# Attention heads put in place by transfers instead of transposes on TensorE, in a token-embedding, attention and mixture-of-experts kernel

## The chip, the cores and the metric

The kernel runs on one core of one Trainium2 chip. The metric is the device time of one execution in microseconds. Three executions of the kernel before took 4377.68, 4379.1 and 4381.44 us; their median is 4379.1 us.

## What is computed

For 16 sequences of 1024 tokens with 256 channels:

```python
h = take(weight.T, tokens) + bias                      # embedding
x = layernorm(h)
q, k, v = split(x @ w_qkv.T + b_qkv)                   # 16 heads of 16 channels
attn = softmax(q @ k.T * 16 ** -0.5)
h = h + concat_heads(attn @ v) @ w_out.T + b_out
y = layernorm(h)
probs = sigmoid(y @ gate_w.T)                          # 16 experts, the best 2 per token
# every expert takes its first 2560 tokens in order; gelu(x w1) w2, weighted, added to h
```

All of it is float32 in and out. The change touches only the path from `attn @ v` to `@ w_out.T`.

## The kernel before

**Two parts.** `attention_and_routing` handles embedding, attention, gate and the sending of rows to the experts' slots, and takes the first three quarters of the time. `experts` handles the two products of the experts. The change is in the first part alone.

**Windows and steps.** The first part runs windows w = -1 to 16, one batch (sequence) each, of 128 steps t (`WIN`). A window has four groups of 32 steps (`STEPS`); a group is one unit of four heads. Every engine has its own program with the same loop over t, and meets the others at semaphores only. In a step, TensorE makes two blocks of scores for the softmax (L840, stack of 50 rows, less the maximum), two blocks of scores from which only the maximum is wanted (L833; these are 42 steps ahead, `LEAD`), and the product of probabilities with v (L866). ScalarE takes the exponential of the first kind of block (L553), VectorE the row maximum of the second (L679). Each kind has a ring of three banks of PSUM, so that TensorE is at most three blocks ahead of its reader. The text calls an even step with the odd one behind it a pair; a window has 64.

**Small work.** A table `SMALL` (L69) gives each even step at most one piece of small work for TensorE, written out by hand in the constants of L49 to L57: the q and k projections (`qk`, 16 steps), v (8), turns of normalised rows (`x_turn`, `x2_turn`, 4 each), the turn of the maxima (`max_turn`, 4), the turn of the heads' outputs (`o_turn`, 8), the turn of the divided heads (`on_turn`, 4), the output projection (`out`, 8), the gate (2) and the ranks (1). All of it goes through one bank, `m_ps`. The step after, ScalarE or VectorE empties it (`empty_small`). Where an even step has no small work, the product with v is done in two halves of 256 columns, one in each step (L853).

**The path of the heads.** The four heads of a unit come out of L866 by channel: in `o_ps`, head h has its 16 output channels at partitions 32h to 32h+15 and, from a column of ones in v, the softmax sum at partition 32h+16. ScalarE copies the 128x512 block to `oT` at steps 18 and 2 of a group (L535, `O_AT`), a half `nh` of the tokens each time. `o_turn` (L743) transposes it in four pieces; VectorE takes the reciprocal of the sums (L655) and multiplies (L659) into `o_n`, by token. When the four units of a batch are done, `on_turn` (L767, steps 10 to 16) transposes `o_n` back, ScalarE copies it to `turned` (L511), and `out` (L776, from step 26) multiplies by `w_out`.

**Other queues.** SyncE issues its transfers in the order of its program. At step 8 of a group (`QK_AT` + 8, in the last group step 108) it waits for the two GpSimd subtractions of L412 and issues twelve transfers of 128 KB that build the stacks of q and k (L337, L340); TensorE waits for them at step 22 of the group (L823; step 118 for the last). At step 25 it issues the maxima (L345), which TensorE needs at the next group's step 0. In windows 0 and 1 it also issues 80 transfers of 516 KB that clear the experts' slots (L327), two in five steps. At step 78 it stores 1 MB of `h2` (L349). GpSimd gathers the next batch's embedding rows (L418, 8 indirect transfers at steps 2 to 11), adds biases (L423, L436), normalises (L391), splits the maxima (L398, L400, from step 23 of a group, for `max_turn` at step 24), and sends rows to the slots: `SEND_AT` (L463), 8 indirect transfers for the first choice and 8 for the second; before the second 8 it waits until the first 8 have landed (L460). VectorE chooses the experts (`choose_experts`, L581) in nine steps from two behind the gate, and gives slots (`give_slots`, L614) behind the ranks.

## Time and profile before

| | before |
|---|---|
| three runs | 4377.68, 4379.1, 4381.44 us |
| profiled execution | 4382.09 us |
| its span | 4380.4 us |
| PE busy | 4235.6 us, 97% |
| VectorE busy | 3429.6 us, 78% |
| ScalarE busy | 2977.7 us, 68% |
| GpSimd busy | 1623.4 us, 37% |
| mean granted TensorE clock | 0.98 |

The profile is of one execution. Busy shares are over the whole span, and TensorE's matmuls are pipelined, so that its busy share says little of what a piece of work costs. That is read from start to start: how much later the next matmul starts because of it. A line such as L679 is a line of the kernel's source; "a <- b" behind a group names what ended most of the idle time ahead of it. The first 3310 us are the windows 0 to 15 with their lead; then comes a short tail, then the experts until the end.

### The profile page before, as it was taken

How to read it: one execution, taken by the hardware profiler on the slowest of the kernel's cores; microseconds unless marked ns; L12 is line 12 of the kernel's file. 1: busy time of each engine (PE TensorE's matmuls, PEld its weight loads, DVE VectorE, ACT ScalarE, POOL GpSimd, SP SyncE). 2: the span in 40 equal slices, each digit the busy share in tenths (PEclk: the TensorE clock that was granted, in tenths of full speed). 3: DMA queues.
4: the chain of work that ended last, by engine and by line, in shares of the span. 5: the costliest groups of instructions: out<-in, count | busy, mean ns of one | idle time of the engine just before them, and what ended most of it. 6: DMA issues, size and time to landing. Idle time of an engine off the chain costs nothing. (4 is left out here: it accounts for less than half of the span.)

```text
span 4380.4 us, 73920 instructions
## 1 busy us (share of the span) xinstructions
PE 4235.6 (97%) x27340; PEld 2198.1 (50%) x27340; DVE 3429.6 (78%) x6626; ACT 2977.7 (68%) x5618; POOL 1623.4 (37%) x1352
## 2 busy tenths in 40 slices
PE   6999999999999999999999999999994999999998
PEld 2334343433333343434333333434332899999997
DVE  6888989898998898998989988898972554555543
ACT  0777877777877878787778778787883444444443
POOL 2212423332423424233324233242213455555555
PEclk6999999999999999999999999999997999999999
DMA  3777323232322233222323222332211556565564
GB/s 56 180 167 162 70 40 60 40 57 42 45 40 40 45 46 54 40 41 40 45 42 48 40 40 42 45 56 41 31 26 44 90 107 108 106 109 97 107 112 63
DMA packets 223990, 291.74 MB, mean 67 GB/s; under 512 B 36880, under 2 KB 189200, under 8 KB 223632
## 3 DMA queue, kind: packets, MB, share of 16 engines
q1 hardware_dynamic: 158544, 221.28, 27.4%
q0 software_dynamic: 64512, 64.16, 10.6%
q8 instruction: 218, 3.57, 0.4%
q10 hardware_dynamic: 576, 1.57, 0.3%
q14 instruction: 140, 1.15, 0.1%
HBM read 77.24 MB, written 135.33 MB: 49 GB/s over the span
## 5 line engine op out<-in xcount | busy, mean ns | idle before, releaser
L679 DVE TENSOR_REDUCE half_max<-s_ps 128x1 f32<-128x512 f32 x4096 | 2596.9, 684 | 334.9 <-PE s_ps L833 329.3
L553 ACT ACTIVATE probs<-s_ps 128x512 f32<-128x512 f32 x4096 | 2215.1, 599 | 608.2 <-PE s_ps L840 579.3
L833 PE MATMUL s_ps<-k_stack,q_stack 48*128 48x512 f32 x4096 | 1538.7, 457 | 32.1 <-DMA q_stack<-qk_part 15.2
L840 PE MATMUL s_ps<-q_stack,k_stack 50*128 50x512 f32 x4096 | 1526.0, 450 | 11.6 <-DMA k_stack<-qk_part 10.6
L840 PEld LDWEIGHTS s_ps<-q_stack,k_stack 50*128 50x128 f32 x4096 | 644.3, 185 | 1187.5 <-ACT probs L553 938.0
L866 PE MATMUL o_ps<-probs,v_sb 128*32 128x512 f32 (+1 forms) x8920 | 1112.5, 571 | 0.5 <-ACT probs L553 0.5
L973 POOL DMA_INDIRECT out_rows<-y,token_of x320 | 522.2, 1632 | 472.8 <-DVE y L1053 215.4
L833 PEld LDWEIGHTS s_ps<-k_stack,q_stack 48*128 48x128 f32 x4096 | 634.4, 187 | 103.7 <-DVE half_max L679 76.8
L412 POOL TENSOR_TENSOR qk_part<-qk_full,qk_part 128x512 fp32r<-128x512 f32 x128 | 164.2, 1283 | 1175.7 <-ACT qk_part L492 1175.3
L1018 ACT ACTIVATE hid_full<-hid_ps 128x512 f32<-128x512 f32 x320 | 191.6, 599 | 543.7 <-PE hid_ps L1093 543.7
L1105 PE MATMUL y_ps<-w,hid 128*128 128x256 f32 x3840 | 479.6, 285 | 0.0
L1105 PEld LDWEIGHTS y_ps<-w,hid 128*128 128x128 f32 x3840 | 465.3, 192 | 0.1
L1093 PE MATMUL hid_ps<-rowsT,w 128*128 128x512 f32 x1920 | 455.0, 393 | 5.1 <-DVE rowsT L1040 5.1
L1062 DVE TENSOR_TENSOR hid<-hid_full,hid 128x512 fp32r<-128x512 f32 x320 | 218.9, 692 | 257.8 <-ACT hid L1019 257.8
L1093 PEld LDWEIGHTS hid_ps<-rowsT,w 128*128 128x128 f32 x1920 | 358.4, 190 | 77.4 <-issue 3.0
L866 PEld LDWEIGHTS o_ps<-probs,v_sb 128*32 128x32 f32 x8920 | 175.6, 108 | 386.6 <-issue 213.2
L464 POOL DMA_INDIRECT slot_rows<-xn,slot_at x256 | 253.2, 989 | 296.3 <-DVE xn L638 194.5
L752 PE MATMUL m_ps<-xnT,wqk 128*128 128x512 f32 x500 | 284.0, 650 | 0.1
L1053 DVE TENSOR_TENSOR y<-y_ps,weight_of 128x512 f32<-128x512 f32 x160 | 110.7, 692 | 200.5 <-PE y_ps L1105 190.8
L1019 ACT ACTIVATE hid<-hid_ps 128x512 fp32r<-128x512 f32 x320 | 189.9, 593 | 0.0
L398 POOL CAST max_part<-row_max 128x32 fp32r<-128x32 f32 x64 | 13.4, 210 | 357.0 <-DVE row_max L685 357.0
L391 POOL TENSOR_SCALAR xn<-h,mv,rstd 128x256 f32<-128x256 f32 x120 | 145.2, 1223 | 1.6
(137 smaller groups left out, 2904.9 us busy)
## 6 DMA issues: line engine op xcount, KB each, us to landing
q_stack<-qk_part SPq DMA_DIRECT2D x384, 128.0 KB, 6.0
k_stack<-qk_part SPq DMA_DIRECT2D x372, 128.0 KB, 6.4
slot_rows<-empty SPq DMA_DIRECT2D x80, 516.0 KB, 9.7
rows<-slot_rows SPq DMA_DIRECT2D x80, 516.0 KB, 4.5
out_rows<-h SPq DMA_DIRECT2D x16, 1024.0 KB, 9.9
w_raw<-in_w SPq DMA_DIRECT2D x32, 512.0 KB, 6.1
out_rows<-y,token_of POOLq DMA_INDIRECT x320, 3.8
slot_rows<-xn,slot_at POOLq DMA_INDIRECT x256, 2.1
```

The lines of the kernel that those rows point to most:

```text
L464: pool.indirect_dma_start(dram["slots"], bass.IndirectOffsetOnAxis(ap=slot_at[:, n, k:k + 1], axis=0), xn2[:, n, :], None, bounds_check=SL ...
L553: act.activation(probs[(t // 2) % 2][:, 2 * hp + i, :], s2_ps[:, ((w * WIN + t) * 2 + i) % RING, :], ACT.Exp, scale=HD ** -0.5).then_inc(e ...
L679: dve.tensor_reduce(half_max[u % 2][:, at, step % 2:step % 2 + 1], s1_ps[:, (u * SC + step * 2 + i) % RING, :], AX.X, ALU.max).then_inc(s1 ...
L752: last = pe.matmul(ps[:, :], wqk[:, c, gb, :], xnT[:, c, 512 * half:512 * half + 512], start=(c == 0), stop=(c == CC - 1))
L833: pe.matmul(s1_ps[:, block % RING, :], q_stack[gb][at:at + KQ, pair * N + n * P:pair * N + n * P + P], k_stack[gb][at:at + KQ, cols:cols + ...
L840: pe.matmul(s2_ps[:, block % RING, :], k_stack[g][at:at + KS, hp * N + mt * P:hp * N + mt * P + P], q_stack[g][at:at + KS, cols:cols + 512 ...
L866: last = pe.matmul(o_ps[32 * hh:32 * hh + 32, cols], v_sb[:, g, mt, hh, :], probs[lp % 2][:, hh, cols], start=(mt == 0), stop=(mt == NT - 1))
L973: pool.indirect_dma_start(dram["out_rows"], bass.IndirectOffsetOnAxis(ap=token_of[:, k % TE, n:n + 1], axis=0), y[k % 2][:, n, :], None, c ...
L1018: act.activation(hid_full[k % 2][:, f, :], hid_ps[:, f, 0:ST], ACT.Gelu).then_inc(gelu_s, 1)
L1062: dve.tensor_tensor(hid[k % 2][LO][:, f, :], hid_full[k % 2][:, f, :], hid[k % 2][HI][:, f, :].bitcast(F32), ALU.subtract).then_inc(hid_lo, 1)
L1093: last = pe.matmul(hid_ps[:, f, 0:ST], w1[e_par][a][:, c, f * P:(f + 1) * P], rowsT[par][b][:, c, :], start=((c, a, b) == terms[0]), stop= ...
L1105: last = pe.matmul(y_ps[:, q, (n % 2) * C:(n % 2) * C + C], hid[par][a][:, f, n * P:(n + 1) * P], w2[e_par][b][:, f, :], start=((f, a, b) ...
```

## The change

`oT` is not transposed any more. For each half of a unit SyncE issues, one step behind the copy (`HEADS_AFTER`), four transfers of 16 partitions x 512 that place the heads' channels in `heads`, and one that lays the 4 x 512 sums out as 64 x 32 in `sums`. Four steps behind the copy VectorE takes the reciprocal of 64 x 32. Five behind, SyncE writes it to DRAM, and seven behind, reads it back spread over the 16 channels of each head, 64 x 512, into `inverse_wide`. Twelve behind, once in two units and for each half, GpSimd multiplies `heads` and `inverse_wide` (128 x 512) into `turned`, by channel, which is what `out` reads. `o_turn`, `on_turn`, ScalarE's copy of the latter and VectorE's multiply go. `x2_turn` gets a tile of its own (`x2T`). The ones in v now fill columns 16 to 31. The small work is laid out anew: the output projection moves from steps 26 to 76 to steps 8 to 28, `x2_turn` from 86 on to 58 on, the gate from 96 to 82, the ranks from 110 to 96, the sends from 116 to 102 and from 126 to 110, the last q and k projection from 100 to 98; the store of `h2` from 78 to 30. Steps 16, 40, 52, 86, 90 to 94, and 106 to 118, 122 to 126 have no small work then: 17 even steps, where 5 had none.

```diff
@@ -46,24 +46,25 @@
 S1_ROWS = (1, 0)
-QK_AT = (0, 32, 64, 100)
-OT_AT = (8, 40, 72, 108)
-ON_AT = (10, 12, 14, 16)
-V_AT = ((18, 22, 42, 44), (78, 80, 82, 112))
+QK_AT = (0, 32, 64, 98)
+OUT_AT = (8, 10, 12, 14, 18, 20, 26, 28)
+V_AT = ((22, 30, 42, 44), (74, 76, 78, 80))
 X_AT = (46, 48, 50, 54)
-OUT_AT = (26, 28, 30, 58, 60, 62, 74, 76)
-X2_AT = (86, 90, 92, 94)
-GATE_AT, RANK_AT = (96, 98), 110
-OT0_AT, MAX_AT = 20, 24
+X2_AT = (58, 60, 62, 72)
+GATE_AT, RANK_AT = (82, 84), 96
+MAX_AT = 24
 GATHER_AT = (2, 3, 5, 6, 7, 9, 10, 11)
 EMB_AT = 15
 STAT1_AT = (22, 23, 32, 33, 34, 35, 36, 37, 38)
-LN1_AT, LN2_AT = 40, 80
-LN1_ROWS_AT, LN2_ROWS_AT = (40, 41, 42, 43, 44, 45, 46, 47), (80, 81, 82, 83, 84, 85, 88, 89)
+LN1_AT, LN2_AT = 40, 48
+LN1_ROWS_AT, LN2_ROWS_AT = (40, 41, 42, 43, 44, 45, 46, 47), (48, 49, 50, 51, 52, 53, 57, 58)
 HOLD_AT, BASE_AT = 92, 95
+
+
 O_AT = (18, 2)
-SEND_AT = (116, 126)
+HEADS_AFTER, INVERT_AFTER, KEEP_AFTER, SPREAD_AFTER, DIVIDE_AFTER = 1, 4, 5, 7, 12
+SEND_AT = (102, 110)
@@ -77,10 +78,7 @@
     for g in range(G):
         for i in range(4):
             put(QK_AT[g] + 2 * i, "qk", g + 2, i)
-        put(OT_AT[g], "o_turn", g - 1, 1)
-        put(g * STEPS + OT0_AT, "o_turn", g, 0)
         put(g * STEPS + MAX_AT, "max_turn", g + 1, 0)
-        put(ON_AT[g], "on_turn", -4, g)
         put(X_AT[g], "x_turn", 4, g)
         put(X2_AT[g], "x2_turn", -4, g)
         for i in range(2):
@@ -156,11 +159,16 @@
         max_rows = sb("max_rows", [2 * HG * NT, P])
         probs = [sb(f"probs{i}", [P, HG, 512]) for i in range(2)]
         oT = sb("oT", [P, 2, 512])
-        rsum = sb("rsum", [P, 2, 4 * HG])
-        o_n = sb("o_n", [P, NT, C])
+        heads = sb("heads", [P, 2, 512])
+        sums = sb("sums", [HG * HD, 32])
+        inverse = sb("inverse", [HG * HD, 32])
+        inverse_wide = sb("inverse_wide", [P, 2, 512])
+        x2T = sb("x2T", [P, CC, N])
         turned = sb("turned", [P, CC, N])
         base = sb("base", [P, NT, C])
         h2 = sb("h2", [P, NT, C])
+
+        b_v_wide = h2[:, 0, :].rearrange("p (c n) -> p c n", c=CC)
         stat2 = sb("stat2", [P, NT, 6])
         mv2 = sb("mv2", [P, NT, 2])
         rstd2 = sb("rstd2", [P, NT])
@@ -263,8 +271,8 @@
             name, lu, part = work
             u, b = w * G + lu, w + lu // G
             return {
-                "o_turn": (on_s, u * 2 + part + 1), "qk": (qk_out, u * 2 + part // 2 + 1), "v": (v_s, u * 2 + part + 1),
-                "max_turn": (max_rows_s, u + 1), "on_turn": (onT_s, b * 4 + part + 1), "out": (h2_s, b * NT + part + 1),
+                "qk": (qk_out, u * 2 + part // 2 + 1), "v": (v_s, u * 2 + part + 1),
+                "max_turn": (max_rows_s, u + 1), "out": (h2_s, b * NT + part + 1),
                 "x_turn": (xT_s, b * 4 + part + 1), "x2_turn": (x2T_s, b * 4 + part + 1), "gate": (gate_s if part else gate_t_s, b + 1),
                 "rank": (picked_s, b * 2 + 2),
             }[name]
@@ -344,6 +352,28 @@
                             for r in range(PAIR):
                                 sp.dma_start(q_stack[(g + 1) % G][HALF * r + KQ:HALF * r + KS, :].bitcast(F32),
                                              max_rows[32 * r:32 * r + 32, :]).then_inc(max_in[(g + 1) % G], 16)
+                        for lu, nh in halves_of_heads(t, HEADS_AFTER):
+                            if here(flags, lu):
+
+                                i = (w * G + lu) * 2 + nh
+                                wait(sp, oT_s, i + 1)
+                                wait(sp, wide_in, 16 * i)
+                                wait(sp, on_s, w * G + lu // 2 * 2 - 1 + nh)
+                                wait(sp, heads_in, 16 * HG * i)
+                                for h in range(HG):
+                                    at = 64 * (lu % 2) + HD * h
+                                    sp.dma_start(heads[at:at + HD, nh, :], oT[32 * h:32 * h + HD, nh, :]).then_inc(heads_in, 16)
+                                sp.dma_start(sums[:, :], oT[HD:P:32, nh, :]).then_inc(sums_in, 16)
+                        for lu, nh in halves_of_heads(t, KEEP_AFTER):
+                            if here(flags, lu):
+                                wait(sp, inverse_s, (w * G + lu) * 2 + nh + 1)
+                                sp.dma_start(dram["inverse"].rearrange("(p n) -> p n", n=32), inverse[:, :]).then_inc(inverse_out, 16)
+                        for lu, nh in halves_of_heads(t, SPREAD_AFTER):
+                            if here(flags, lu):
+                                wait(sp, inverse_out, 16 * ((w * G + lu) * 2 + nh + 1))
+                                at = 64 * (lu % 2)
+                                sp.dma_start(inverse_wide[at:at + 64, nh, :],
+                                             dram["inverse"].rearrange("(h n) -> h n", h=HG).unsqueeze(1).broadcast_to((HG, HD, 512))).then_inc(wide_in, 16)
                         if t == OUT_AT[-1] + 2 and prv:
                             wait(sp, h2_s, w * NT)
                             sp.dma_start(dram["out"][w - 1], h2[:, :, :]).then_inc(h2_st, 16)
@@ -372,11 +402,8 @@
                 pool.affine_select(out=before_bf[:, :], in_=ones_bf[:, :], compare_op=ALU.is_gt, fill=0.0, base=0,
                                    pattern=[[1, P]], channel_multiplier=-1).then_inc(consts, 1)
                 for g in range(G):
-                    pool.memset(v_sb[:, g, :, :, HD:32], 0.0).then_inc(v_init, 1)
-                pool.wait_ge(v_init, G)
-                for g in range(G):
-
-                    pool.memset(v_sb[:, g, :, :, HD:HD + 1], 1.0).then_inc(consts, 1)
+
+                    pool.memset(v_sb[:, g, :, :, HD:32], 1.0).then_inc(consts, 1)
                 pool.wait_ge(consts, CONSTS)
                 pool.wait_ge(loads, 16 * LOADS)
@@ -422,6 +449,16 @@
                                 wait(pool, emb_in[n], (w + 2) * 16)
                             pool.tensor_tensor(emb[:, :, :], emb[:, :, :], b_tok[:, :].unsqueeze(1).broadcast_to((P, NT, C)),
                                                ALU.add).then_inc(emb_b, NT)
+                        for lu, nh in halves_of_heads(t, DIVIDE_AFTER):
+                            if here(flags, lu) and lu % 2 == 1:
+
+                                i, b = (w * G + lu) * 2 + nh, w + lu // G
+                                wait(pool, heads_in, 16 * HG * (i + 1))
+                                wait(pool, wide_in, 16 * (i + 1))
+                                if lu % G == 1:
+                                    wait(pool, out_mm, (b - 1) * NT + 4 * nh + 4)
+                                pool.tensor_tensor(turned[:, lu % G // 2, 512 * nh:512 * nh + 512], heads[:, nh, :], inverse_wide[:, nh, :],
+                                                   ALU.mult).then_inc(on_s, 1)
                         if t == HOLD_AT and cur:
@@ -500,11 +537,10 @@
                         act.wait_ge(max_turn, u + 1)
                         wait(act, max_in[g_before], (b_before + 1) * 16 * PAIR)
                         act.activation(max_rows[:, :], ps[0:2 * HG * NT, 0:P], ACT.Copy).then_inc(max_rows_s, 1)
-                    elif name in ("x_turn", "on_turn", "x2_turn"):
+                    elif name in ("x_turn", "x2_turn"):
                         came, went, dst, free, n = {
                             "x_turn": (x_turn, xT_s, xnT, v_turn, b * NT),
-                            "on_turn": (on_turn, onT_s, turned, gate_mm, b),
-                            "x2_turn": (x2_turn, x2T_s, turned, out_mm, b * NT + NT),
+                            "x2_turn": (x2_turn, x2T_s, x2T, gate_mm, b),
                         }[name]
                         act.wait_ge(came, b * 4 + part + 1)
                         wait(act, free, n)
@@ -531,7 +567,8 @@
                                 u = w * G + lu
                                 act.wait_ge(av_s, u * NT * 2 + nh * NT + NT)
-                                wait(act, o_turn, (u - 1) * 2 + nh + 1)
+                                wait(act, heads_in, 16 * HG * ((u - 1) * 2 + nh + 1))
+                                wait(act, sums_in, 16 * ((u - 1) * 2 + nh + 1))
                                 act.activation(oT[:, nh, :], o_ps[:, :], ACT.Copy).then_inc(oT_s, 1)
                         empty_small(t, w, flags)
                         if w < 0 and t == QK_AT[g] + 8 and here(flags, g + 2):
@@ -648,16 +685,7 @@
                     name, lu, part = work
                     u, b, gb = w * G + lu, w + lu // G, lu % G
                     ps = bank(w, t - 1)
-                    if name == "o_turn":
-                        dve.wait_ge(o_turn, u * 2 + part + 1)
-                        heads = ps[:, :].rearrange("p (n h d) -> p n h d", n=4, h=HG)
-                        sums = rsum[:, part, :].rearrange("p (n h) -> p n h", n=4)
-                        then(dve.reciprocal(sums, heads[:, :, :, HD]), rsum_s, u * 2 + part + 1)
-                        if gb == 0:
-                            wait(dve, on_turn, b * 4)
-                        dst = o_n[:, 4 * part:4 * part + 4, 64 * gb:64 * gb + 64].rearrange("p n (h d) -> p n h d", h=HG)
-                        dve.tensor_tensor(dst, heads[:, :, :, 0:HD], sums.unsqueeze(3).broadcast_to((P, 4, HG, HD)), ALU.mult).then_inc(on_s, 1)
-                    elif name == "out":
+                    if name == "out":
                         dve.wait_ge(out_mm, b * NT + part + 1)
                         dve.wait_ge(held_s, b + 1)
                         dve.tensor_tensor(h2[:, part, :], ps[:, 0:C], h2[:, part, :], ALU.add).then_inc(h2_s, 1)
@@ -683,6 +711,10 @@
                             dve.wait_ge(s1_max, (u + 1) * SC)
                             wait(dve, parts_s, u * 2)
                             dve.tensor_reduce(row_max[:, :], half_max[u % 2][:, :, :], AX.X, ALU.max).then_inc(row_max_s, 1)
+                        for lu_heads, nh in halves_of_heads(t, INVERT_AFTER):
+                            if here(flags, lu_heads):
+                                dve.wait_ge(sums_in, 16 * ((w * G + lu_heads) * 2 + nh + 1))
+                                dve.reciprocal(inverse[:, :], sums[:, :]).then_inc(inverse_s, 1)
                         if prv and (t - 3 in OUT_AT or t == OUT_AT[-1] + 4):
                             n = OUT_AT.index(t - 3) if t - 3 in OUT_AT else NT
                             wait(dve, h2_s, (w - 1) * NT + min(n + 1, NT))
@@ -740,12 +772,7 @@
                 def do_small(work, w, ps):
                     name, lu, part = work
                     u, b, gb = w * G + lu, w + lu // G, lu % G
-                    if name == "o_turn":
-                        pe.wait_ge(oT_s, u * 2 + part + 1)
-                        for n in range(4):
-                            last = pe.transpose(ps[:, n * P:(n + 1) * P], oT[:, part, n * P:(n + 1) * P], ident[:, :])
-                        last.then_inc(o_turn, 1)
-                    elif name == "qk":
+                    if name == "qk":
                         half, c = part // 2, part % 2
                         if c == 0:
                             pe.wait_ge(xT_s, b * 4 + 2 * half + 2)
@@ -774,7 +798,7 @@
                         pe.wait_ge(xn2_s, b * NT + 2 * part + 2)
                         turn4(ps, xn2, part, x2_turn)
                     elif name == "out":
-                        pe.wait_ge(onT_s, b * 4 + part // 2 + 1)
+                        pe.wait_ge(on_s, b * G + G - 2 + part // 4 + 1)
                         for c in range(CC):
                             last = pe.matmul(ps[:, 0:C], turned[:, c, part * P:part * P + P], wo[:, c, :],
                                              start=(c == 0), stop=(c == CC - 1))
@@ -808,7 +832,7 @@
                 def window(w, flags):
                     prv, cur, nxt = flags
-                    before = ("max_turn", 0, 0) if cur else ("o_turn", -1, 0) if prv else None
+                    before = ("max_turn", 0, 0) if cur else ("rank", -2 * G, 0) if prv else None
                     users = {}
                     if w == 0:
```

## Rows read from the trace of the kernel before

**Rows 1.** The page, costliest groups: xcount | busy us, mean ns | idle before, releaser.
```profile
L679 DVE TENSOR_REDUCE half_max<-s_ps 128x1 f32<-128x512 f32 x4096 | 2596.9, 684 | 334.9 <-PE s_ps L833 329.3
L833 PE MATMUL s_ps<-k_stack,q_stack 48*128 48x512 f32 x4096 | 1538.7, 457 | 32.1 <-DMA q_stack<-qk_part 15.2
```
**Rows 2.** Busy time by engine in window 6 (stretch in us, then its length).
```profile
1315.42:1516.57 201.15, 199.96 (x1299) 79.54 (x1295) 181.45 (x365) 159.57 (x307) 69.93 (x64) 1.00 0.29 44
```
**Rows 3.** Timeline of PE: start us, us, line, operation, xcount.
```profile
1602.38 0.49 PE L840 MATMUL s_ps<-q_stack,k_stack 50*128 50x512 f32 x1
...
1603.04 0.66 PE L736 MATMUL m_ps<-ident,xn 128*128 128x128 f32 x4
...
1605.28 0.50 PE L840 MATMUL s_ps<-q_stack,k_stack 50*128 50x512 f32 x1
...
1608.03 0.50 PE L840 MATMUL s_ps<-q_stack,k_stack 50*128 50x512 f32 x1
...
1611.43 0.50 PE L840 MATMUL s_ps<-q_stack,k_stack 50*128 50x512 f32 x1
```
**Rows 4.** The same timeline at steps 118 and 120 of window 6.
```profile
1503.89 0.50 PE L840 MATMUL s_ps<-q_stack,k_stack 50*128 50x512 f32 x1 [0.58 <-DMA k_stack<-qk_part]
...
1506.37 0.49 PE L840 MATMUL s_ps<-q_stack,k_stack 50*128 50x512 f32 x1
```
**Rows 5.** Timeline of DVE where the experts are chosen.
```profile
1475.72 0.22 DVE L587 TENSOR_SCALAR gate_p<-gate_e 128x128 f32<-128x128 f32 x1
...
1487.93 0.83 DVE L607 TENSOR_TENSOR hot<-expert_iota,sel 128x128 f32<-128x128 f32 x1
1488.68 1.28 DVE L679 TENSOR_REDUCE half_max<-s_ps 128x1 f32<-128x512 f32 x2
```
**Rows 6.** Groups by line and shape, 1500 to 2500 us (about 5 windows).
```profile
L412 POOL TENSOR_TENSOR qk_part<-qk_full,qk_part 128x512 fp32r<-128x512 f32 x40 | 51.4, 1284 | 359.2 <-ACT qk_part L492 359.1
...
L569 DVE BATCH_NORM_STATS2 stat<-h 128x6 f32<-128x256 f32 x40 | 16.7, 417 | 0.0
...
L655 DVE RECIPROCAL rsum<-m_ps 128x16 f32<-128x16 f32 x40 | 9.9, 248 | 0.0
```
**Rows 7.** SyncE's stack transfers at step 108 of window 6: timeline, first and last of twelve.
```profile
1488.64 0.59 SPq L337 DMA_DIRECT2D q_stack<-qk_part  x1
...
1495.61 0.59 SPq L340 DMA_DIRECT2D k_stack<-qk_part  x1
```
**Rows 8.** The six transfers of L340 among them, issue to landing.
```profile
DMA to landing us min/median/max: 3.8/6.2/8.2
```
**Rows 9.** Gathers L418 at 1324 to 1331 us, no stack transfer under way.
```profile
DMA to landing us min/median/max: 2.7/2.8/2.8
```
**Rows 10.** Four gathers L418, 1331 to 1337 us, beside the stack transfers.
```profile
DMA to landing us min/median/max: 2.7/5.2/7.1
```
**Rows 11.** Timeline of POOL: the last first-choice send, the first two second-choice sends.
```profile
1512.09 0.98 POOL L464 DMA_INDIRECT slot_rows<-xn,slot_at  x1 [0.30 <-issue]
...
1515.47 0.99 POOL L464 DMA_INDIRECT slot_rows<-xn,slot_at  x1 [0.78 <-POOL xn L461]
1516.77 0.98 POOL L464 DMA_INDIRECT slot_rows<-xn,slot_at  x1 [0.30 <-issue]
```
**Rows 12.** Timeline of ACT in window 6, which starts at 1315.42.
```profile
1318.95 0.60 ACT L535 ACTIVATE oT<-o_ps 128x512 f32<-128x512 f32 x1 [0.18 <-PE o_ps L866]
```
**Rows 13.** The same timeline, second half of q and k.
```profile
1328.00 0.68 ACT L492 ACTIVATE qk_part<-m_ps,b_qk 128x512 fp32r<-128x512 f32 x1
```
**Rows 14.** Seven clearing transfers L327 behind a stack, 187 to 197 us.
```profile
L327 SPq DMA_DIRECT2D slot_rows<-empty x7: 578/851/3116, 187.1 to 195.1; - x7
...
DMA to landing us min/median/max: 9.0/11.9/12.9
```
**Rows 15.** Timeline of the tail: the last copy of heads, the first output product behind it.
```profile
3312.45 0.60 ACT L535 ACTIVATE oT<-o_ps 128x512 f32<-128x512 f32 x1 [1.19 <-PE o_ps L866]
...
3316.43 0.81 PE L779 MATMUL s_ps<-wo,turned 128*128 128x256 f32 x3
```

More of the change, by code:

```diff
@@ L95, with halves_of_heads @@
 SMALL = table_of_small_work()
+def halves_of_heads(t, after):
+    return [((t - after) // STEPS - nh, nh) for nh in range(2) if (t - after) % STEPS == O_AT[nh]]
 def small_work(t):
@@ L766, in do_small @@
                                      ident[:, :]).then_inc(max_turn, 1)
-                    elif name == "on_turn":
-                        pe.wait_ge(on_s, b * G * 2 + G * 2)
-                        turn4(ps, o_n, part, on_turn)
                     elif name == "x_turn":
@@ L787, in do_small @@
                                 for i in range(4):
-                                    last = pe.matmul(ps[32 * i:32 * i + 32, 0:2 * P], gw[:, c, :], turned[:, c, 2 * P * i:2 * P * i + 2 * P],
+                                    last = pe.matmul(ps[32 * i:32 * i + 32, 0:2 * P], gw[:, c, :], x2T[:, c, 2 * P * i:2 * P * i + 2 * P],
                                                      start=(c == 0), stop=(c == CC - 1))
@@ L1133, in lm_tower @@
     slots = nc.dram_tensor("slot_rows", (SLOTS, ROW), F32).ap()
+    inverse = nc.dram_tensor("inverse_sums", (HG * 512,), F32).ap()
     dram = {
```

15 lines of the change are left out of this document (7 added, 8 removed).

## The prediction

> **What bounds the kernel now.** I read the page's costliest groups first [rows 1]. VectorE's maxima wait for TensorE for 334.9 us in all; TensorE's L833 waits 32.1 us, and half of that is for a transfer. So through the attention part TensorE sets the pace, and VectorE is close behind it. Then one full window [rows 2]: 201.15 us, with PE busy in 199.96 and DVE in 181.45. The PE timeline prices small work from pair to pair [rows 3]: a pair with four 128x128 transposes takes 2.90 us (1602.38 to 1605.28), one with a single transpose 2.75, one with an output product 3.40. Pairs with q and k or with v are within 0.02 of the last in the same view. A pair with no small work takes 2.48 us [rows 4]. That is the real value of an empty slot: 0.43 us less than with a turn, although the transposes fill 0.66 us, since without small work the product with v is done in halves.
>
> VectorE's floor is close. A reduction is busy 684 ns [rows 1], but two back to back take 1.28 us together [rows 5], so each costs 0.60, and four take 2.40 us a pair. An empty pair has 0.08 us left for anything else on VectorE.
>
> **The change, part by part.** I sum for one full window; windows 1 to 14 are alike.
>
> *Turns removed.* Twelve pairs fall from 2.91 to 2.48: -5.2 us. As a check, the 64 pairs of before: 16 of 3.39, 8 of 3.42, 8 of 3.40, 20 of 2.91, 4 of 2.75, gate 6.1, ranks 2.8, 5 of 2.48, is 199.3. The window takes 201.15 [rows 2]. Of the 1.8 between them 0.6 is a wait for the stack at step 118 [rows 4], and 1.2 is VectorE. The same sum for the new table, with 8 turns and 17 empty pairs, is 194.1.
>
> *VectorE's other work, moved onto empty pairs.* It loses a reciprocal and a multiply in eight pairs and gets a reciprocal of 32 elements; 16 elements take 248 ns [rows 6], and I take 0.3. That fits anywhere but where work is dense. The choice of experts runs from 1475.72 to 1488.68 [rows 5]: 12.96 us with 14 reductions of 0.60 in it, so 4.6 us of its own, 0.55 of which is L607 waiting (0.83 against 0.28 for its twin) while GpSimd ran L412. Before, this fell on q and k pairs of 3.39 us with 1.0 to spare; now it falls on steps 86 to 95, four empty pairs and one of 2.75. VectorE needs 12.0 + 4.2 + 0.4 = 16.6 us there, TensorE 12.7: +3.9. With three blocks of ring nothing of it is given back later. At steps 16 and 22 statistics (417 ns each [rows 6]) meet short pairs: +0.8. Together 4.7 in place of 1.2.
>
> *The stack at step 118.* Twelve transfers leave SyncE in 7.6 us [rows 7] and the last lands 8.2 us after its issue [rows 8]: 15.2 us from the first, at 1503.84, just as step 118 starts [rows 4]. They now start at step 107 instead of 108.9, but the eleven steps up to 118 are all empty, 1.24 us each: 13.7 us. TensorE waits 1.5 us.
>
> *The sends.* Eight first-choice sends now leave from step 102.7, one per 1.28 us [rows 11]. The last four run beside the stack. Gathers of the same 128 rows land in 2.8 us when alone [rows 9] and in up to 7.1 beside a stack, later ones later [rows 10]; alone, a send's wait before the second eight makes the gap 1512.09 to 1515.47, 3.4 us [rows 11]. With the stack's start as zero the eighth send leaves at 3.8 and lands, like the gathers, near 11; the second eight leave from 12 to 21. Only behind them in GpSimd's program stands the split of the maxima (step 119), done at 22.7, while `max_turn` (step 120) asks for it at 15.3 + 2.5 + 0.7 = 18.5. TensorE waits 4.2 us. If the sends land as if alone, the split is done by 18 and the wait is nothing.
>
> *The inverse sums for the output product.* The last half of a batch must be in `turned` for the fifth `out`, behind the scores of step 18, at 30.4 us of the window. `oT` is done at 4.1 [rows 12]; the sums are back by 9; VectorE inverts at 12; the write leaves at 12.4 and lands by 15. Then SyncE reaches step 8: q and k are split once ScalarE is done at 13.3 [rows 13] and GpSimd 1.3 later [rows 6], at 14.6. Twelve stack transfers go first. The spread leaves at 22.3 and lands behind them: 14.6 + 15.2 + 1.1 (one more 128 KB at the stack's pace) = 30.9. GpSimd multiplies in 1.3 [rows 6], at 32.3: 1.9 us late. Bounds: nothing, if the spread doesn't queue behind the stack; 4.0, if it moves slower. I take 2.5.
> The Trainium skill, DMA: Bandwidth & Descriptors, section Why a DMA increments its semaphore by 16 and not by 1, says that a transfer runs on the largest number of engines up to 16 that divides the outer dimension of both sides. For the spread (4 heads against 64 partitions) that would be four engines. By it the sum would hold the upper bound, 4.0, in place of 2.5, which is 21 us more over 14 windows. No row here shows a transfer of this shape.
>
> *Costed at nothing.* SyncE has 56 more transfers per window of 0.6 us [rows 7]: 34 us, on 34 us of stacks; it idles otherwise. Four GpSimd products of 1.3 us lie in its idle time. Sums are back 5.2 us behind `oT` (four issues and a landing of 2.8 [rows 9]), and VectorE asks at 6.0 at the earliest. ScalarE loses four copies. If the 5.2 is short, each us costs TensorE nearly one.
>
> Sum per window: 194.1 + 4.7 + 1.5 + 4.2 + 2.5 = 207.0, against 201.15: +5.9, in 14 windows +82.
>
> *Windows 0 and 1.* Clearing transfers fill SyncE's queue. Seven behind a stack land up to 12.9 us after issue [rows 14], 14 us after the stack's last, 2.0 each. Now `heads` and `sums` of each unit's first half are issued behind a stack and three to five of these, 15.2 + 1.1 + 6 to 10 + 1.2 us after the stack's start; VectorE asks 15 to 22 us after it. I work out 6.5 us of stall for four units in window 0 (26) and 2.5 and 4.5 in window 1 (7). Window 0 gains seven turns (-3). The bounds are 0 and 45.
>
> *Tail.* From `oT` to the first product it is 4.0 us [rows 15]; the new way is five issues, three transfers one after the other, a reciprocal and a multiply, about 11. Half is hidden by the first four products: +5. Window 15: -2.
>
> Total: 82 + 26 + 7 - 3 + 5 - 2 = +115. Against the profiled execution's 4382.1 that is 4497, and against the median, 3.0 us lower, 4494.
>
> **Rivals.**
>
> *The sends land unhindered*: everything but the wait at 120, -59: 4435. Sends alone land a little sooner than gathers. Against it, rows 10.
>
> *Only the dense VectorE stretch, the stack and windows 0 and 1 cost*: 194.1 + 4.7 + 1.5 is 200.3, -0.9 a window: -12 + 30 + 3 = +21, 4400.
>
> *Faster.* If transfers of 2 KB pieces get through beside the stack and the clearing (spread in place before 29 us, sums in 6 us everywhere), TensorE waits nowhere: 194.1 + 4.7 = 198.8, -2.3 a window, -32, windows 0 and 15 -5, tail +5: about 4347. The spread's landing at 29 us of the window is where it tips. For it: SyncE's queue is idle two thirds of the time. Against: tails of 8.2 us in rows 8, with TensorE pinned to the last one in rows 4.
>
> *A lock on VectorE.* L607 took 0.83 us until GpSimd's L412 was over [rows 5]. GpSimd adds the biases (L436, four times the columns of L412, so an estimated 5 us) right behind the split of step 87, so it may meet the choice of experts: up to 4.6 us a window, +64: 4558. By my times it ends just ahead of the first two-input operation of step 91.
> The Trainium skill, SBUF: State Buffer, section SBUF: two separate sides, calls the pair of ports that the two share an exclusive lock for the whole instruction. By that rule, the trace's 0.83 us agrees.
>
> **How the numbers follow.** Forecast 0.42, sends unhindered 0.22, only the small costs 0.11, faster 0.17, lock 0.08. A measurement of this kernel tells about 0.2%, 9 us, from no change. Faster takes 0.17, same 0.05 out of the small costs, slower the rest, 0.78. The range leaves out the deeper half of the faster case and what lies beyond the lock: 4360 to 4560.
>
> **What would show it.** In a full window of the changed profile: no transposes of `oT`; idle time of PE ahead of L833 or L840 at step 118 by a stack transfer; idle time ahead of `max_turn` by GpSimd, with sends right ahead of L400; idle time ahead of the fifth `out` by GpSimd's multiply, which itself waited for the spread; pairs of about 3.3 us between steps 86 and 95 with DVE full. In windows 0 and 1, DVE idle before the new reciprocal by a transfer. A full window under 201 us would prove the forecast wrong. So would a spread that lands before the stack's last transfer, or a multiply that nobody waits for.

## The result and the profile after

The changed kernel takes 4605.7 us (four runs, 4603.04 to 4611.67) against 4380.3 us for the kernel before on the same chip: 1.0516 times as long, 95% interval 1.0497 to 1.0534. The profiled execution has a span of 4609.9 us, 229.5 more than before. The direction was forecast, the size was not: the forecast was 4494, the range ended at 4560.

Two lines of the page of the changed kernel answer to [rows 1]; ahead of them is the line of TensorE's granted clock (tenths of full speed, in 40 slices):

```profile
PEclk6999999999999999999899999999998799999999
...
L707 DVE TENSOR_REDUCE half_max<-s_ps 128x1 f32<-128x512 f32 x4096 | 2599.9, 683 | 512.3 <-PE s_ps L857 499.1
...
L857 PE MATMUL s_ps<-k_stack,q_stack 48*128 48x512 f32 x4096 | 1616.3, 475 | 77.3 <-DVE half_max L707 57.7
```

The maxima are the same work (2599.9 against 2596.9 us busy) but now wait 499.1 us for TensorE, 170 more than before. TensorE still sets the pace, and it is slower. The mean granted clock fell from 0.98 to 0.94.

From here on, the time of a window or a pair is taken from PE's timeline, from the start of its first score matmul to that of the next window or pair. Windows 0 to 15 of the changed kernel take 212.9, 222.5, then 210.8 to 219.3 (mean of windows 2 to 14: 215.2), and 188.0 us; before it was 197.0, 201.3, a mean of 201.2, and 183.1. Of the 229.5 us, 182 lie in the thirteen windows 2 to 14 (14.0 each), 16 and 21 in windows 0 and 1, 5 in window 15, 7 behind the last window, and the first window starts 2 us earlier.

TensorE's waits between 700 and 3300 us, which is about twelve windows. The columns are the sum in us, how often, and the longest:

```profile
PE m_ps L792 <- POOL max_part L427: 41.8, 12, 4.8
PE m_ps L803 <- POOL turned L460: 34.5, 12, 3.7
PE s_ps L857 <- DVE half_max L707: 29.3, 67, 0.9
PE s_ps L864 <- DMA k_stack<-qk_part: 19.2, 12, 1.9
```

These are the waits of the forecast, once in each window: the turn of the maxima waits 3.5 us for GpSimd's split (forecast 4.2), the fifth output product 2.9 us for GpSimd's multiply (forecast 2.5), step 118 waits 1.6 us for the stack (forecast 1.5), and VectorE stops TensorE in short pieces. The places and the sizes are nearly right. The windows are not: 215.2 instead of 207.0.

The rest is in the rows by stretch (us; length; busy time of PE, PEld, DVE, ACT and POOL; granted clock; DMA share; GB/s). The first row is a whole window, the others lie in the same window:

```profile
1405.63:1624.10 218.47, 206.83 (x1331) 78.66 (x1327) 180.66 (x357) 158.13 (x303) 74.99 (x68) 0.93 0.31 50
1440.04:1450.28 10.24, 10.24 (x37) 3.56 (x36) 5.33 (x11) 3.44 (x7) 3.30 (x1) 0.50 0.03 7
1556.10:1569.70 13.60, 13.30 (x72) 4.00 (x70) 10.99 (x41) 6.75 (x14) 4.18 (x1) 0.50 0.03 12
1610.70:1617.50 6.80, 4.65 (x21) 1.49 (x25) 1.68 (x3) 1.72 (x4) 1.61 (x4) 0.50 0.07 15
```

Window 6 of before was granted 1.00 throughout [rows 2]. Here three stretches run at 0.50, the lower of the two levels, 1.2 instead of 2.4 GHz. The first and the third go with one of the long waits, the second with the short waits for VectorE in the choice of experts. The PE timeline around the first and the third:

```profile
1435.48 0.49 PE L864 MATMUL s_ps<-q_stack,k_stack 50*128 50x512 f32 x1
...
1438.99 1.10 PE L803 MATMUL m_ps<-wo,turned 128*128 128x256 f32 x4 [2.78 <-POOL turned L460]
...
1440.03 0.79 PE L864 MATMUL s_ps<-q_stack,k_stack 50*128 50x512 f32 x1
1441.18 1.94 PE L890 MATMUL o_ps<-probs,v_sb 128*32 128x512 f32 x8
1443.04 0.79 PE L864 MATMUL s_ps<-q_stack,k_stack 50*128 50x512 f32 x1
...
1612.85 0.45 PE L792 MATMUL m_ps<-ident,max_part 128*128 128x128 f32 x1 [4.82 <-POOL max_part L427]
```

A score matmul takes 0.79 instead of 0.49 us behind the wait, and the product with v 1.94 instead of 1.06 us. In the stretch from 1440 to 1450 TensorE is busy for 10.24 of 10.24 us: nothing waits there, and it is slow all the same. Over windows 2 to 14 the clock is at half for 23.9 us per window, and before it never was.

### The profile page after: what moved, and what is told of

The parts are those of the page before. It is cut to its first block and busy times, and to the rows that moved or that the text cites. A ratio compares the mean times of both kernels' runs of the same rounds, so it can differ in the third digit from the quotient of the medians.

```text
span 4609.9 us, 75673 instructions
## 1 busy us (share of the span) xinstructions
PE 4311.5 (94%) x27820; PEld 2174.0 (47%) x27820; DVE 3410.0 (74%) x6498; ACT 2958.1 (64%) x5554; POOL 1704.1 (37%) x1412
## 5 line engine op out<-in xcount | busy, mean ns | idle before, releaser
L707 DVE TENSOR_REDUCE half_max<-s_ps 128x1 f32<-128x512 f32 x4096 | 2599.9, 683 | 512.3 <-PE s_ps L857 499.1
L857 PE MATMUL s_ps<-k_stack,q_stack 48*128 48x512 f32 x4096 | 1616.3, 475 | 77.3 <-DVE half_max L707 57.7
L864 PE MATMUL s_ps<-q_stack,k_stack 50*128 50x512 f32 x4096 | 1597.8, 469 | 24.8 <-DMA k_stack<-qk_part 23.4
L864 PEld LDWEIGHTS s_ps<-q_stack,k_stack 50*128 50x128 f32 x4096 | 662.7, 193 | 1240.4 <-ACT probs L590 907.0
L890 PE MATMUL o_ps<-probs,v_sb 128*32 128x512 f32 (+1 forms) x10168 | 1217.1, 553 | 0.4 <-ACT probs L590 0.4
L857 PEld LDWEIGHTS s_ps<-k_stack,q_stack 48*128 48x128 f32 x4096 | 652.5, 195 | 164.0 <-DVE half_max L707 142.5
L890 PEld LDWEIGHTS o_ps<-probs,v_sb 128*32 128x32 f32 x10168 | 205.7, 111 | 476.9 <-issue 296.5
L1086 DVE TENSOR_TENSOR hid<-hid_full,hid 128x512 fp32r<-128x512 f32 x320 | 218.8, 691 | 257.8 <-ACT hid L1043 257.8
L460 POOL TENSOR_TENSOR turned<-heads,inverse_wide 128x512 f32<-128x512 f32 x64 | 81.7, 1277 | 693.0 <-DMA inverse_wide<-inverse_sums 364.7
L1077 DVE TENSOR_TENSOR y<-y_ps,weight_of 128x512 f32<-128x512 f32 x160 | 110.7, 692 | 200.2 <-PE y_ps L1129 188.4
L803 PE MATMUL m_ps<-wo,turned 128*128 128x256 f32 x488 | 144.4, 420 | 51.7 <-POOL turned L460 51.7
```

Source lines behind the costliest of these rows:

```text
L707: dve.tensor_reduce(half_max[u % 2][:, at, step % 2:step % 2 + 1], s1_ps[:, (u * SC + step * 2 + i) % RING, :], AX.X, ALU.max).then_inc(s1 ...
L857: pe.matmul(s1_ps[:, block % RING, :], q_stack[gb][at:at + KQ, pair * N + n * P:pair * N + n * P + P], k_stack[gb][at:at + KQ, cols:cols + ...
L864: pe.matmul(s2_ps[:, block % RING, :], k_stack[g][at:at + KS, hp * N + mt * P:hp * N + mt * P + P], q_stack[g][at:at + KS, cols:cols + 512 ...
L890: last = pe.matmul(o_ps[32 * hh:32 * hh + 32, cols], v_sb[:, g, mt, hh, :], probs[lp % 2][:, hh, cols], start=(mt == 0), stop=(mt == NT - 1))
L1086: dve.tensor_tensor(hid[k % 2][LO][:, f, :], hid_full[k % 2][:, f, :], hid[k % 2][HI][:, f, :].bitcast(F32), ALU.subtract).then_inc(hid_lo, 1)
```

## Experiments

The first three move parts of the new table and leave the transfers as they are. The next two put a wait into the kernel before, to test the clock; the one behind them goes back to the changed kernel. The last two look at windows 0 and 1. Times of windows are from one profiled execution each. Each ratio is to the kernel before on the same chip, with its 95% interval.

**The second sends behind the split of the maxima.**

```diff
-SEND_AT = (102, 110)
+SEND_AT = (102, 120)
```

> The changed kernel, with the second eight sends moved from steps 110 to 117 to steps 120 to 127, behind the split of the maxima (step 119). A full window took 215.2 us, against 207.0 forecast. Theory (waits, and a lower TensorE clock behind each wait): the pair at step 120 falls from 7.57 us to about 2.8 and those at 122 to 126 lose another 1.8, so a window falls by 6.6 to about 208.6 and the time by 14 x 6.6 = 92 us, to about 4514; the stretch at half clock after step 120 is gone. Rival (the wait alone costs, the clock is low for another reason): the three pairs behind 120 stay long, the window falls by 4.8 at most, the time by 67 us, to 4539. Second rival (another wait takes its place, as GpSimd's multiply of step 126 now stands behind the sends): less than 30 us.

4550.6 us, ratio 1.0381 (1.0349 to 1.0414): 55 us less than the changed kernel. The wait at step 120 is gone: that pair takes 3.71 us instead of 7.57, and the three behind it 2.78, 2.62 and 2.55 instead of 3.55, 2.90 and 2.76. The window gets 5.0 us shorter (210.2) where a wait of 3.5 went, and the half clock loses 5.8 us of its 23.9. The sends in front of the split are the cause of this wait. The gain is smaller than the theory of the clock had it (92 us), and by the total it is even under the rival's 67 (by the window it is 5.0, against the rival's 4.8 at most). The clock still falls behind the other stops, and window 0 came out 8 us longer here, with 48.9 us at half clock in place of 32.3. This run alone doesn't decide for the clock.

**The spread ahead of the stack in SyncE's queue.**

```diff
-... KEEP_AFTER, SPREAD_AFTER, DIVIDE_AFTER = 1, 4, 5, 7, 12
+... KEEP_AFTER, SPREAD_AFTER, DIVIDE_AFTER = 1, 4, 5, 5, 12
```

> The changed kernel, with the spread of the inverse sums issued at step 7 in place of 9, so in front of the twelve stack transfers. Theory (the spread queues behind the stack in SyncE's queue): GpSimd's multiply no longer waits, the pair at step 18 falls from 7.74 us to 3.39 and those at 20 to 24 lose about 0.8, the window falls by 5.2, the time by 73 us, to about 4533. Rival (the spread is slow of itself, because it runs on few engines): it then lands some us later than a 128 KB stack transfer would, but still before step 14; the stack behind it gets later by as much, and part of the gain goes to the wait at step 118 only if the last group is touched, which it isn't, as its spread was already in front. Then the gain is the same 73 us and the landing time alone tells. If the wait at 18 has another cause, nothing changes.

4558.8 us, ratio 1.0413 (1.0389 to 1.0437): 47 us less. SyncE's timeline of the changed kernel, first and last stack transfer with the spread behind them:

```profile
1420.34 0.61 SPq L345 DMA_DIRECT2D q_stack<-qk_part  x1
...
1427.37 0.59 SPq L348 DMA_DIRECT2D k_stack<-qk_part  x1
1428.00 0.57 SPq L375 DMA_DIRECT2D inverse_wide<-inverse_sums  x1
```

And of this experiment:

```profile
1414.40 0.61 SPq L375 DMA_DIRECT2D inverse_wide<-inverse_sums  x1
1415.12 0.62 SPq L345 DMA_DIRECT2D q_stack<-qk_part  x1
```

With the spread in front, the pair at step 18 takes 3.39 us instead of 7.74, and L803 waits for L460 no more. The window gets 4.1 us shorter where a wait of 2.9 went, again less than expected (73 us in all), as the half clock still lasts 20.5 us. So the queue position was the cause, not the transfer's own duration.

**Both, and the choice of experts back beside longer pairs.** The gate moves from steps 82 and 84 to 94 and 96, the ranks to 108, the sends to 114 and 124.

```diff
-GATE_AT, RANK_AT = (82, 84), 96
+GATE_AT, RANK_AT = (94, 96), 108
-SEND_AT = (102, 110)
+SEND_AT = (114, 124)
-... SPREAD_AFTER, DIVIDE_AFTER = 1, 4, 5, 7, 12
+... SPREAD_AFTER, DIVIDE_AFTER = 1, 4, 5, 5, 12
```

> The changed kernel with three repairs: the spread in front of the stack; the gate at steps 94 and 96 and the ranks at 108, so that the choice of experts falls on the q and k pairs again; the sends at 114 and 124. Theory (the four places explain the whole loss in full windows): a window is 194.1 + 0.8 for three pairs that run without halves + 0.8 for statistics + 1.2 for the choice + 2 for the stack = about 199, the clock stays at its higher level in windows 2 to 14, and the time is 4605.7 less 14 x 16 = about 4380, the same as the kernel before within 15 us. Rival (the turns were worth nothing, or the transfers themselves cost TensorE time): a window over 203 us, time over 4430.

4369.8 us, ratio 0.9974 (0.9963 to 0.9986): 236 us less than the changed kernel, with every transfer and every multiply of the new path still there. One window, in the columns of above:

```profile
1328.80:1526.50 197.70, 195.76 (x1323) 75.82 (x1319) 178.62 (x357) 158.08 (x303) 75.32 (x69) 1.00 0.35 56
```

The clock is back at 1.00 (in twelve of the windows 2 to 14; one has 6.8 us at half clock and takes 200.2) and the window takes 197.8 us, 3.4 less than before. That is what the removed turns are worth here, net of the 3.7 us by which the window still exceeds the bare sum of 194.1. TensorE's waits from 700 to 3200 us are 76 for VectorE, none over 0.4 us, and one of 1.2 us for a stack: none is for a transfer or a multiply of the new path. The loss in the full windows lay in the table.

**A wait put into the kernel before.** Six spare GpSimd copies of 128x896 in front of the split of the maxima. They feed nothing: outputs, transfers and small work are those of before.

```diff
+if t == 119 and prv and nxt:
+    for i in range(6):
+        wait(pool, spare_s, (w - 1) * 6 + i + 1)
+        pool.tensor_copy(spare[:, 0, :], spare[:, 1, :]).then_inc(spare_s, 1)
```

> The kernel before, with six needless copies of 128 x 896 on GpSimd (about 0.83 us each) in front of the split of the maxima at step 119, in windows 1 to 14. TensorE then waits at step 120 for some 4.5 us, once per window, and nothing else differs. Theory (a wait of this length lowers the clock behind it): a window grows by more than the wait, by 6 to 7 us, 90 us in all, and the pairs at 122 and 124 are longer than 2.48 us at a granted clock of 0.5. Rival (a wait costs just itself): 4.5 us a window, 63 us in all.

4525.0 us, ratio 1.0334 (1.0316 to 1.0352): +143 us, 10.2 in each of the 14 windows (9.7 in windows 2 to 14 of the profiled execution), for a wait of 3.8 us, more than I had expected of the clock too (6 to 7). Its timeline of PE at step 120, then three stretches with the granted clock:

```profile
1567.67 0.45 PE L772 MATMUL m_ps<-ident,max_part 128*128 128x128 f32 x1 [3.76 <-POOL max_part L403]
1569.19 1.93 PE L873 MATMUL o_ps<-probs,v_sb 128*32 128x512 f32 x8
1571.06 0.79 PE L847 MATMUL s_ps<-q_stack,k_stack 50*128 50x512 f32 x1
1573.91 0.50 PE L847 MATMUL s_ps<-q_stack,k_stack 50*128 50x512 f32 x1
```

```profile
1353.50:1374.00 20.50, 19.52 (x93) 6.09 (x93) 10.30 (x16) 8.96 (x17) 14.37 (x18) 0.50 0.03 2
1540.00:1565.00 25.00, 22.73 (x159) 9.10 (x159) 24.49 (x61) 19.18 (x36) 8.06 (x8) 1.00 0.52 64
1565.10:1571.90 6.80, 4.23 (x17) 1.38 (x17) 1.29 (x2) 1.36 (x3) 5.28 (x8) 0.50 0.04 6
```

The clock is at 1.00 until the wait, falls within it, and stays down for 6.8 us in this window and 20.5 in the one before; in most it is 17.1. The window with this short stretch takes 208.0 us and those with the long ones 211.7, with the same wait in both (3.76 here, 3.86 in the one before). This is the experiment that settles the cause: one wait costs its own 3.8 us and about 6 more at half clock, with nothing else of the change in the kernel.

The half clock lasts 15.2 us per window (mean of windows 2 to 14). The runs show 9.7 us less the wait of 3.8, which is 5.9 us, so the measured price is 0.39 us for each us at half clock. The Trainium skill, TensorE: Matmul & The Clock Gate, section HAM oscillation, prices the cold penalty as half of the time spent at the lower rate. By that rule it would be an estimated 7.6 us, and the measured 5.9 decides. That not all of the work in such a stretch waits for the array may explain the difference; no run tests it.

**The same with three copies.**

```diff
-    for i in range(6):
+    for i in range(3):
```

> The kernel before with three needless copies on GpSimd in place of six (b1_one_wait_5us: wait of 5.1 us, 10 us per window). TensorE waits some 2.2 us at step 120. Theory (any wait of some us lowers the clock): 14 x 4 = 56 us. Rival (only a long wait lowers it): 2.2 us per window, 31 us in all, no stretch at half clock.

4393.2 us, ratio 1.0029 (1.002 to 1.0039). I had expected a wait of some 2 us, but the split had slack ahead of it: TensorE's waits of this kind sum to 9.6 us in 13 times, 0.74 each. (The 5.1 us in the expectation is by how much the pair at step 120 grew in the run before, 2.78 to 7.84 us; the wait in it was 3.8.) The clock stays at 1.00 in windows 2 to 14, which take 202.0 on the average. So a single wait of 0.7 us is cheap, and the theory that any wait of some us lowers the clock was not put to the test here.

**The choice of experts left where the change put it**, the two other causes removed.

```diff
-SEND_AT = (102, 110)
+SEND_AT = (102, 120)
-... SPREAD_AFTER, DIVIDE_AFTER = 1, 4, 5, 7, 12
+... SPREAD_AFTER, DIVIDE_AFTER = 1, 4, 5, 5, 12
```

> The changed kernel with two of the three repairs, the spread in front of the stack and the second sends at 120, while the gate stays at 82 and the choice of experts on empty steps. It prices that place. Theory: the two repairs gave 4.1 and 5.0 us per window one by one, so a window is 215.2 - 9.1 = 206.1, time about 4605.7 - 14 x 9.1 - 5 = 4474, and the stretch 86 to 96 keeps 6 us over its bare sum, 3.9 of it VectorE's work and the rest TensorE at half clock. Rival (once the other waits are gone the clock holds in this stretch too): the stretch costs 4 us only, a window is 203 to 204, time about 4440.

4469.7 us, ratio 1.0199 (1.0182 to 1.0216), windows of 204.8 us, 6.8 more than with the gate moved. This is nearer to the theory (206.1, 4474) than to the rival (203 to 204, 4440). The six pairs from step 86 to 96 take 21.6 us where bare ones take 15.5 (four of 2.48, 2.75 and 2.8). The half clock still lasts 12.6 us per window. Its waits between 700 and 3200 us:

```profile
PE s_ps L857 <- DVE half_max L707: 29.8, 71, 0.9
PE s_ps L864 <- DMA k_stack<-qk_part: 21.0, 13, 2.1
```

No wait for VectorE is over 0.94 us, and the clock falls all the same in the choice of experts, in twelve of the windows 2 to 14; in window 8, with the same wait of 0.94 us, it does not. Behind the waits for the stack at step 118, of 1.3 to 2.1 us, it falls in six of the thirteen, for 6.8 us and once for 10.2. With 6.8 us at half clock the five pairs from step 118 on take 15.4 us, against 12.9 in the windows where it held. So waits of this length lower the clock in some windows and not in others. In window 6 of the changed kernel it fell at 1556.1, with nothing ahead of it but short waits for VectorE, of which this one in PE's timeline is the longest:

```profile
1555.02 0.49 PE L857 MATMUL s_ps<-k_stack,q_stack 48*128 48x512 f32 x1 [0.93 <-DVE half_max L707]
```

A wait of 0.88 to 0.93 us stands at this place in each of the windows 2 to 14, and in five of them the clock did not fall.

The parts now sum up. Removed singly, the two long waits gave 4.1 and 5.0 us a window, both together 10.4 (215.2 to 204.8), and moving the choice of experts, which puts work on the steps ahead of the stack too, gives the other 6.8 (to 198.0).

**Windows 0 and 1: the clearing transfers issued by GpSimd**, on top of the third experiment.

```diff
-sp.dma_start(dram["slots_t"][...], empty[:, :, :]).then_inc(zeroed, 16)
+pool.dma_start(dram["slots_t"][...], empty[:, :, :]).then_inc(zeroed, 16)
```

> a3_all_three (4369.8 us; full windows 197.8 us, but windows 0 and 1 213.3 and 211.1), with the 80 clearing transfers and the spare one issued by GpSimd's queue in place of SyncE's, at the same steps. Theory (heads and sums wait behind the clearing in SyncE's own queue): sums arrive in time, windows 0 and 1 fall by some 10 us each, the time by 15 to 25 us, to about 4350. Rival (the transfer engines are simply full, whatever the queue): windows 0 and 1 stay at 211 to 213 or the stacks get late in place of the sums.

4360.6 us, ratio 0.9947 (0.993 to 0.9963), 9 us less than the third experiment, where 15 to 25 were expected. Windows 0 and 1 take 219.1 and 209.5 us in the profiled execution, the slowest of the four, where the third had 213.3 and 211.1: no gain to see there, and the 9 us have no cause yet. Window 0 spent 48.7 us at half clock, against 32.1 in the third. VectorE's waits for the sums did go down, from 24.7 to 5.5 us in these two windows, but the stacks got late in their place, as the rival had it. TensorE waits for them, between 105 and 530 us (0.9 us in the third experiment):

```profile
PE s_ps L863 <- DMA k_stack<-qk_part: 7.8, 3, 6.4
```

**The clearing transfers placed between the others**, in SyncE's queue and also on top of the third experiment: 28 before window 0 and the rest in steps where no stack and no heads are due.

```diff
+steps = [-127] * CLEAR_FIRST[0] + [-55] * CLEAR_FIRST[1] + [s for s in range(2 * WIN) if s % STEPS in (4, 5, 26, 27, 28, 29, 30, 31) and s not in (WIN + 30, WIN + 31, WIN + 4)]
...
+for n in CLEAR_AT.get(w * WIN + t, ()):
+    sp.dma_start(dram["slots_t"][n], empty[:, :, :]).then_inc(zeroed, 16)
```

> a3_all_three with the clearing transfers still in SyncE's queue, but issued where nothing urgent follows for 10 us: 12 at the start, 16 behind the first stack of the lead, and in windows 0 and 1 at steps 4, 5 and 26 to 31 of a group. Theory (order in the queue): no wait for sums in windows 0 and 1, each near 198 to 202, the time 20 to 28 us below 4369.8, about 4345, if the lead stays as long as it is. Rival (full engines): the lead gets longer by 10 us or more as its loads share with the clearing, and the gain is below 15 us. Against the kernel before (4381.8) theory says a ratio of 0.992.

4333.9 us (4332.06 to 4336.55), ratio 0.989 (0.9873 to 0.9906): the fastest version, 1.1% under the kernel before, and more than the 20 to 28 us expected. Window 0 of it:

```profile
115.70:304.30 188.60, 185.86 (x1343) 70.44 (x1341) 166.78 (x285) 154.63 (x295) 44.19 (x38) 0.99 0.59 127
```

Windows 0 and 1 take 188.6 and 198.9 us, 37 less than in the third experiment; the first window starts 4.8 us later in return. The two had 8.3 us at half clock in place of 49.2, so part of the 37 is the clock's.

## Why the forecast was off, step by step

**What bounds the kernel: right.** TensorE sets the pace, VectorE is close. In the six pairs of the choice of experts and behind the statistics VectorE stopped TensorE, as forecast.

**The bare sum of the pairs: close.** I left out 0.8 us: pairs at steps 16, 112 and 114 take 2.74 instead of 2.48 us. They have no small work, but a neighbour with some, and the product with v changes between halves and whole.

**VectorE's other work: right; the clock came on top of it.** The stretch of steps 86 to 96 took 6.6 us more than bare pairs on the average, forecast 3.9. Pairs 86 to 94 take 2.47, 5.06, 3.75, 3.97 and 3.39 us, where I had looked for 3.3 each. With the two long waits gone it was still 6.1 us. The windows of the changed kernel part VectorE from the clock. In five of the thirteen (5, 7, 10, 12 and 14) the clock stayed at 1.00 in these six pairs; the first row below is such a window, the second is window 6 (columns as above):

```profile
1337.39:1356.65 19.26, 17.12 (x143) 6.34 (x139) 18.87 (x62) 13.72 (x26) 6.99 (x4) 1.00 0.03 10
1551.12:1573.87 22.75, 21.52 (x143) 7.27 (x139) 19.52 (x63) 13.37 (x26) 6.96 (x4) 0.70 0.03 8
```

All five take 19.3 us, 3.8 over the bare 15.5, and that is VectorE's share. The other eight have 6.8 to 20.5 us at half clock there and take 20.6 to 25.6. So 2.8 of the 6.6 us are the clock. (The forecast's sum takes 4.2 where its own 4.6 less 0.55 is 4.05; with that it gives 3.8.) The 0.8 for statistics came out as 0.4, at step 24.

**The stack at step 118: right**, 1.6 us against 1.5.

**The sends: right in cause, place and nearly in size.** The row of GpSimd that waits for the sends' landing, and the sends behind it, in window 6:

```profile
1592.56 0.98 POOL L501 DMA_INDIRECT slot_rows<-xn,slot_at  x1 [0.30 <-issue]
1601.24 0.20 POOL L498 COPY xn<-weight 128x8 f32<-128x8 f32 x1 [7.71 <-DMA slot_rows<-xn,slot_at]
1602.22 0.99 POOL L501 DMA_INDIRECT slot_rows<-xn,slot_at  x1 [0.78 <-POOL xn L498]
...
1611.18 0.97 POOL L501 DMA_INDIRECT slot_rows<-xn,slot_at  x1 [0.31 <-issue]
...
1612.46 0.24 POOL L427 TENSOR_TENSOR max_part<-row_max,max_part 128x32 fp32r<-128x32 f32 x1
```

The stack starts near 1588.7. The second eight leave 13.5 to 22.5 us behind it (forecast 12 to 21), and the split is done at 24.0 (forecast 22.7). The wait was 4.8 us here and 3.5 on the average (forecast 4.2). The first experiment removed it by moving the sends alone. The rival "the sends land unhindered" falls: from the last first-choice send to the first second-choice send it is 9.66 us, against 3.38 in [rows 11], where the stack was out of the way.

**The inverse sums: right in cause and place.** The multiply in window 6 starts 31.96 us behind the window's start, forecast 30.9:

```profile
1437.59 1.26 POOL L460 TENSOR_TENSOR turned<-heads,inverse_wide 128x512 f32<-128x512 f32 x1 [13.64 <-DMA inverse_wide<-inverse_sums]
```

It waited 13.64 us for the spread, and TensorE 2.9 us on the average for it (forecast 2.5, upper bound 4.0). The spread left at 22.4 (forecast 22.3). How wide it ran is seen in the DMA packets from 1434.4 to 1436.8, behind the last packets of the stack:

```profile
q1 hardware_dynamic: 70, 0.13, 25.9%
```

These are 70 packets, of which the spread makes 64 (2 KB each, 128 KB), and they take 25.9% of 16 engines: about four. The rule on the largest divisor in the Trainium skill, DMA: Bandwidth & Descriptors, section Why a DMA increments its semaphore by 16 and not by 1, gives four; by that rule, the trace agrees. The sum by it had the upper bound of 4.0, and 2.9 was measured. The stack's last packets ended at 28.8 us of the window, sooner than my 29.8.

**Windows 0 and 1: right in sum by luck.** Forecast +23 and +13, measured +15.9 and +21.2. VectorE waited for the sums in window 0 (105 to 318 us):

```profile
DVE inverse L717 <- DMA sums<-oT: 16.3, 4, 4.3
```

Four waits, as forecast, of 4.1 us and not 6.5; in window 1 there was one, of 3.1, where I had 7 us. What the forecast had too much there, the clock filled: 32.3 and 30.7 us at half clock, against 19.2 and none before. The last experiment shows what clearing, waits and clock cost together: 37 us in two windows, when the clearing is moved out of the way.

**The tail and window 15:** +7.0 and +4.9 against +5 and -2. From the last copy of `oT` (3534.90) to the first product (3546.91) it is 12.0 us, forecast 11.

**The lock on VectorE did not decide.** In window 6 the bias add L473 ran from 1555.74 to 1560.28, the first two-input operation of the choice at 1563.33, so they did not meet there. And the 3.8 us of the undisturbed windows leave no room for it.

**The step that failed: that a wait costs TensorE what it lasts.** The terms 1.5, 4.2 and 2.5 were added as they stand; the runs show waits of 1.6, 3.5 and 2.9, 8.0 us against 8.2. The window was 8.2 us longer than the forecast nevertheless, 0.8 of it by the short pairs above; the other 7.4 lie in 23.9 us at half clock, 0.31 us for each, under the 0.39 of the wait put into the kernel before. The windows among themselves say the same: three with 34.1 us at half clock take 218.8 to 219.3, four with 10.2 to 13.7 take 210.8 to 211.7. My bounds had one price for each wait, and a term of nothing, for which I gave no reason, for what comes behind it, so neither the forecast nor the range held this. The fact was open to me: the mean clock of [rows 2] was 1.00, TensorE was busy in 199.96 of 201.15 us, and a change that stops it for several us four times a window needed a term for it.

| per window, mean of 2 to 14 | window, us | half clock, us |
|---|---|---|
| before | 201.2 | 0.0 |
| changed | 215.2 | 23.9 |
| changed, sends behind maxima | 210.2 | 18.1 |
| changed, spread first | 211.1 | 20.5 |
| changed, both | 204.8 | 12.6 |
| changed, both and gate moved | 198.0 | 0.5 |
| before, with one wait of 3.8 us | 210.9 | 15.2 |
| before, with one wait of 0.7 us | 202.0 | 0.0 |

## What to carry to other kernels

In a kernel like this one, whose TensorE hardly ever stops and is granted its full clock, cost a new wait of several us at 1.4 times its length (the two removed here) to 2.6 times (the one put in alone), and look at the granted clock of the stretch behind it before looking for another cause. A removed operation can be worth its slots (3.4 us of 201 here) and still lose, if the table is moved with it: check every queue that a moved issue is now in front of, GpSimd's sends ahead of the split of the maxima and SyncE's stacks ahead of the spread, and put small, urgent transfers in front of large ones. Here no full window lost time by what the transfers take, and four constants (the steps of gate, ranks and sends, and `SPREAD_AFTER`) took 236 us.

## What the runs showed of the hardware that I had not expected

- One wait of 3.8 us in a window that TensorE otherwise fills brings the granted clock to 0.50 for 6.8 us in one window, 17.1 in most and 20.5 in two, at the same wait; windows of 208 and 211.7 us come out of it. Repeated waits of 0.94 us and less for VectorE bring it down as well in eight of thirteen windows of the changed kernel (13.6 us at 0.50 in window 6) and not in the other five; a single one of 0.7 us per window does not.
- Once at 0.50, the clock stayed there for a stretch in which TensorE was busy in 10.24 of 10.24 us.
- From the last of eight sends to the first of the next eight, which waits for their landing, it is 9.66 us beside a stack, against 3.38 without one.
- The clearing transfers delay others from another queue as well: issued by GpSimd they took VectorE's waits for the sums from 24.7 to 5.5 us, but TensorE's for the stack went from 0.9 to 7.8, and windows 0 and 1 stayed about as long as they were (219.1 and 209.5 us against 213.3 and 211.1). Placed between the others they gave back 37 us.
